# Rows of maxima first on the sync queue, w2 in 512 KB loads, and maxima seven steps ahead of the scores

## The chip, the cores and the metric

One Trainium2 chip, all 8 of its cores. The batch of 32 sequences is split by 4 per core (NB = 4 tiles of 128 rows), and the cores don't talk to each other. The time is the device time of the slowest core in microseconds (us); the median of the runs counts. On a core five engines work side by side, each through its own instructions in order: TensorE (PE), VectorE (DVE), ScalarE (ACT), GpSimd (POOL), and SyncE (SP), which here does nothing but issue DMAs and wait for their conditions.

## What is computed

A decoder layer in three parts, each followed by a residual sum and a layer norm:

```python
x = _layernorm(x + _L0_attn_ref(x, L0_attn_Wq, L0_attn_Wk, L0_attn_Wv, L0_attn_Wo), axis=-1)
x = _layernorm(x + _L0_xattn_ref(x, ctx_2048, ctx_2048, L0_xattn_gamma), axis=-1)
x = _layernorm(x + _L0_ffn_ref(x, L0_ffn_w1, L0_ffn_b1, L0_ffn_ln_g, L0_ffn_ln_b, L0_ffn_w2, L0_ffn_b2), axis=-1)
```

The first is causal self attention with rotary positions, 16 heads, width 512. The second is cross attention over the feature axis, with 8 heads: scores of 512 x 512 per head, a softmax, and a product with the context. The third has two products with ternary weights (512 to 2048 and back), whose inputs are rounded to 8 bits; the weights are clipped at their mean magnitude and rounded inside the kernel.

## The kernel before

The kernel has three stages, and on every engine the code of one stage runs into that of the next.

**Self attention** (names with a_), tile by tile. `norm_x1` on DVE gives x1 of a tile; POOL splits it into three bf16 parts (`split_x1`), and the sync queue stores them (`store_parts`, `store_x1`) in DRAM.

**Cross attention** (names with b_). `load_stacks(b, g)` loads for tile b and half g (4 heads) nine pieces of the stored parts: the stacks xs and cs. A softmax needs the largest score of each column first, so each score is computed twice. First for the maxima: `first(k)` does the 32 units of tile 0 one by one while self attention ends, `max_unit` on PE and `pair_max` on DVE do the other tiles' in pairs, 16 per tile. When half a tile is reduced, `rows_of_maxima` on DVE makes rows of them, the sync queue writes these under the stack (`store_max(b, g)`, four small DMAs), and only then may PE do the scores with those rows in the product (`score`). Its main loop has 8 steps for each tile: four scores, ACT's exponentials, two pairs of maxima of the next tile, and the products with the context (`products`). The kernel before runs the maxima one whole tile (eight steps) ahead of the scores.

After half a tile the heads are copied and stored (`store_heads`), their denominators are loaded in another layout (`load_den`), DVE does `reciprocals(b)`, and the result is stored and loaded again, spread over the partitions (`store_rden`, and `load_x2`, which loads heads, x1 and rden). The sync queue works all of this in one order, `step(b, load_x2)`.

**Feed forward** (names with c_). During the cross attention POOL quantises w1 and then w2, 1 MB at a time (`clip`, `round`), each chunk of w2 being loaded by POOL into the place of the chunk of w1 that is done. Then it issues the loads of ln_g, ln_b and b2 (`vectors`) and starts with the tiles: `residual(b)` waits for all three loads of `load_x2(b)`, `x2_rstd(b)` for DVE's statistics. During tile 3 of the cross attention PE already does the transposes and the first product of tile 0 (`early` on PE), for which DVE does `x2_tile(0)`, and `x2_tile(1)` at step 2. The rest is in `finish`. In it DVE does `x2_tile(2)` first, behind the copy of the last heads and the transposed tile 1, and then the last reciprocals (`rest`).

## Time and profile before

| | |
|---|---|
| runs | 302.21, 305.44, 305.41 us, median 305.41 |
| profiled execution | 308.03 us, span of the slowest core 306.2 us |
| spans of cores 0 to 7 | 294.7, 300.1, 299.3, 306.2, 296.8, 299.2, 290.8, 299.9 |
| granted TensorE clock, cores 0 to 7 | 0.898, 0.894, 0.836, 0.823, 0.917, 0.902, 0.903, 0.896 |
| busy on core 3 | PE 80%, DVE 69%, ACT 61%, POOL 60% |
| stages on core 3 | self attention to about 122 us, cross attention 125 to 234, feed forward to the end |

The page profiles the slowest core, 3. Busy shares are means over stages; what a change is worth is read from the waits: which engine stands idle, and what released it.

### The profile page before, as it was taken

To read this page: it belongs to the slowest core of one execution; us is meant where nothing else is said; L and a number is where in the kernel's file an instruction comes from. 1 tells how busy PE (TensorE), PEld (TensorE's weight loads), DVE (VectorE), ACT (ScalarE), POOL (GpSimd) and SP (SyncE) were. 2 spreads that over 40 slices of the span, in tenths; PEclk is the share of its full clock that TensorE was granted. 3 is DMA by queue.
4 is the path that set the end of the run, shared out by engine and by line. 5 is a ranking of instruction groups with operands and counts; after the bars stand their busy time and mean duration, and the time that the engine had idled before them with its cause. 6 is when DMAs were issued, how large, how long until landed. Compare 5 with 4: busy or idle time off the path is not lost.

```text
span 306.2 us, 4046 instructions; the slowest of 8 cores (290.8 to 306.2 us)
## 1 busy us (share of the span) xinstructions
PE 244.8 (80%) x1302; PEld 116.0 (38%) x1302; DVE 211.7 (69%) x301; ACT 185.8 (61%) x371; POOL 184.3 (60%) x198
## 2 busy tenths in 40 slices
PE   0574998999986987699999799999997581974492
PEld 0452786878854532222222122222222230431250
DVE  0375575657869799778788567797332896998873
ACT  1462459588578600466676546677788979697310
POOL 4948095577932342042999699981624878785821
PEclk9998788888885677588888868899999877877988
DMA  6995104809679676016396948348222300000011
GB/s 109 332 339 213 36 0 120 295 19 328 199 153 287 202 178 186 18 47 162 69 256 182 269 161 166 111 110 305 87 86 76 93 15 1 1 2 0 0 68 68
DMA packets 18981, 40.96 MB, mean 134 GB/s; under 512 B 5904, under 2 KB 9296, under 8 KB 16784
## 3 DMA queue, kind: packets, MB, share of 16 engines
q1 hardware_dynamic: 18016, 34.16, 39.1%
q0 software_dynamic: 944, 6.55, 6.7%
q8 instruction: 10, 0.16, 0.2%
q14 instruction: 11, 0.09, 0.1%
HBM read 33.20 MB, written 7.41 MB: 133 GB/s over the span
## 4 chain that ended last, share of the span: by engine, by line
PE 40%; SPq 15%; DMA 14%; DVE 10%; POOL 10%; issue 6%; ACT 3%; POOLq 0%; DVEq 0%; ACTq 0%
PE bank L1132 7%; PE sums L1117 7%; SPq L859 6%; PE bank L607 6%; PE wide L1102 5%; DMA scratch_x_part<-a_x_part 4%; DVE b_smax L1028 3%; SPq L202 3%; DMA stage<-in_wvT 3%; PE sums L1897 3%; DMA b_den<-scratch_heads 3%; DMA scratch_heads<-b_heads 2%; PE wide L658 2%; SPq L867 1%; PE wide L667 1%
## 5 line engine op out<-in xcount | busy, mean ns | idle before, releaser
L982 ACT ACTIVATE b_prob<-bank 128x512 f32<-128x512 f32 x128 | 70.8, 601 | 49.1 <-PE bank L1132 49.0
L1028 DVE TENSOR_REDUCE b_smax<-wide 128x2 f32<-128x1024 f32 x48 | 56.3, 1218 | 16.3 <-PE wide L1102 16.3
L1132 PE MATMUL bank<-b_xs,b_cs 98*128 98x512 bf16 x128 | 48.1, 431 | 4.0 <-DMA b_xs<-b_max_rows 3.4
L1117 PE MATMUL sums<-b_prob,b_vT 128*32 128x512 f32 x256 | 38.7, 680 | 0.2 <-ACT b_heads L973 0.2
L1102 PE MATMUL wide<-b_cs,b_xs 96*128 96x512 bf16 x96 | 34.1, 442 | 2.6 <-DVE b_smax L1028 2.6
L1132 PEld LDWEIGHTS bank<-b_xs,b_cs 98*128 98x128 bf16 x128 | 10.6, 103 | 44.6 <-ACT b_prob L982 25.3
L387 ACT ACTIVATE a_prob<-wide,a_neg_max 128x128 f32<-128x128 f32 x64 | 22.6, 402 | 4.2 <-DVE a_neg_max L491 4.2
L607 PE MATMUL bank<-a_w_hi,a_xT_hi 128*128 128x512 f32 x48 | 15.6, 453 | 11.7 <-ACT a_w_hi L348 11.7
L1859 PE MATMUL wide<-c_w,c_xqT 128*128 128x512 bf16 x64 | 18.6, 446 | 4.4 <-ACT stage L1611 1.9
L1015 DVE TENSOR_REDUCE b_smax<-bank 128x1 f32<-128x512 f32 x32 | 20.2, 683 | 1.9 <-PE bank L1090 1.9
L280 POOL TENSOR_TENSOR a_q_sin<-a_q_raw,a_sin 128x256 f32<-128x256 f32 x8 | 9.1, 1156 | 17.6 <-ACT a_q_raw L355 17.6
L1102 PEld LDWEIGHTS wide<-b_cs,b_xs 96*128 96x128 bf16 x96 | 10.2, 110 | 19.0 <-issue 11.6
L491 DVE TENSOR_REDUCE a_neg_max<-wide 128x4 f32<-128x512 f32 x16 | 10.1, 684 | 10.4 <-PE wide L658 10.4
L440 ACT ACTIVATE a_magnitude<-stage 128x1024 bf16<-128x1024 f32 x16 | 16.9, 1056 | 0.6
L1090 PE MATMUL bank<-b_cs,b_xs 96*128 96x512 bf16 x32 | 15.1, 503 | 1.8 <-ACT a_v L363 1.0
L1388 POOL TENSOR_SCALAR stage<-stage,w_mean,w_neg_mean 128x2048 f32<-128x2048 f32 x8 | 16.3, 2034 | 0.2
L1397 POOL TENSOR_SCALAR stage<-stage,w_scale 128x2048 f32<-128x2048 f32 x8 | 15.9, 1982 | 0.8
L607 PE MATMUL bank<-a_w_lo,a_xT_hi 128*128 128x512 f32 x48 | 14.7, 433 | 1.4 <-DVE a_w_lo L460 1.4
L1399 POOL TENSOR_SCALAR c_w<-stage 128x2048 bf16<-128x2048 f32 x8 | 15.2, 1899 | 0.7
L607 PEld LDWEIGHTS bank<-a_w_hi,a_xT_hi 128*128 128x128 f32 x48 | 10.1, 221 | 14.6 <-issue 11.6
L387 ACT ACTIVATION_READ_ACCUMULATOR a_prob<-wide,a_neg_max 128x1 f32 x64 | 15.5, 243 | 0.0
L499 DVE TENSOR_TENSOR a_prob<-a_prob,a_rden 128x512 f32<-128x512 f32 x16 | 15.0, 936 | 0.5
(191 smaller groups left out, 516.5 us busy)
## 6 DMA issues: line engine op xcount, KB each, us to landing
stage<-in_w2T SPq DMA_DIRECT2D x4, 1024.0 KB, 10.3
stage<-in_w1T SPq DMA_DIRECT2D x4, 1024.0 KB, 8.4
stage<-in_w2T POOLq DMA_DIRECT2D x4, 1024.0 KB, 8.3
b_cs<-scratch_c_part SPq DMA_DIRECT2D x48, 64.0 KB, 3.3
scratch_heads<-b_heads SPq DMA_DIRECT2D x8, 256.0 KB, 3.6
scratch_c_part<-a_c_part SPq DMA_DIRECT2D x12, 128.0 KB
scratch_x_part<-a_x_part SPq DMA_DIRECT2D x12, 128.0 KB
b_xs<-scratch_x_part SPq DMA_DIRECT2D x8, 192.0 KB, 3.4
```

The source lines that it names most:

```text
L387: last = act.activation(prob[:, j, c, :], s_ps[j][:, c * P:(c + 1) * P], ACT.Exp, bias=neg_max[:, j, c:c + 1], accum_out=den[:, j, c:c + 1])
L440: act.activation(magnitude[:, :], w_stage[:, at:at + F // 2], ACT.Abs, accum_out=w_abs[:, m, 2 * c + half:2 * c + half + 1]).then_inc(ffn_ ...
L607: last = pe.matmul(out, *products[n], start=(n == 0), stop=(n == len(products) - 1))
L859: sp.dma_start(tile[p][g][XD * band:XD * (band + n), :, :], src[:, XG * g:XG * (g + 1), :]).then_inc(stack_ld[p][g], 16)
L982: act.activation(prob[k % 8][:, :], e_ps[bank_of(UNITS * b + k)][:, :], ACT.Exp, scale=0.25).then_inc(exp_done, 1)
L1015: dve.tensor_reduce(smax[g][:, e, j, qc:qc + 1], e_ps[k % BANKS][:, :], AX.X, ALU.max, negate=True).then_inc(max_done, 1)
L1028: dve.tensor_reduce(smax[g][:, :, j, qc], m_ps[u % 2][:, :, :], AX.X, ALU.max, negate=True).then_inc(max_done, 1)
L1102: last = pe.matmul(m_ps[u % 2][:, e, :], *max_operands(b, slot, qc, e), start=True, stop=True)
L1117: last = pe.matmul(av_ps[2 * XD * h:2 * XD * (h + 1), :], vT[b % 2][:, lc, XG * g + h, :], prob[(XG * n + 2 * j + e) % 8][:, :], start=(lc ...
L1132: pe.matmul(e_ps[bank_of(UNITS * b + 2 * u + e)][:, :], cs[p][g][0:ROWS, 2 * e + j, lc * P:(lc + 1) * P], xs[p][g][0:ROWS, 2 * e + j, :], ...
L1388: pool.tensor_scalar(part, part, w_mean[:, m:m + 1], w_neg_mean[:, m:m + 1], ALU.min, ALU.max).then_inc(w_clipped, 1)
L1859: pe.matmul(h_ps[:, n, :], xqT[b % 2][:, c, :], w1[:, c, n * D:(n + 1) * D], start=(c == 0), stop=False)
```

## The change

It has five parts.

1. Sync queue, end of self attention: the order is written out. The stacks of tile 0 come ahead of the next loads, the rows of maxima (0, 0) go out right behind the last c_part store, and rows (0, 1) ahead of the stacks (1, 1).
2. The maxima run 14 pairs (seven steps) ahead instead of 16. `first` does 28 units, and every pair comes one step later in the main loop; `out_projection` of the last tile is spread over six places instead of twelve.
3. Sync queue, main loop: rows of maxima come ahead of the stacks; the heads' and the denominators' places move, and `store_rden(b - 1)` now stands inside `load_x2`, right ahead of the load that needs it.
4. w2 is loaded in halves of 512 KB, the second half one `clip` later.
5. POOL does `residual(1)` right behind `residual(0)`, ahead of the scales of tile 0; DVE does `x2_tile(2)` at step 7 of tile 3, ahead of the copy of the last heads; `reciprocals(2)` follow step 2.

```diff
-        ffn_at = {1: (0, 1), 2: (2, 3), 3: (4, 5), 4: (6, 7)}
-        for t in range(1, NB + 3):
+        ffn_at = {1: (0, 1), 2: (2, 3), 3: (4, 5)}
+        for t in range(1, NB):
...
+        store_normalised(0)
+        load_stacks(0, 0)
+        load_stacks(0, 1)
+        load_ctx(NB - 1)
+        load_x(NB - 2)
+        store_parts(NB - 2, "c_part", c_split, c_part, cpart_st)
+        load_ffn(6)
+        load_ffn(7)
+        store_normalised(1)
+        store_parts(NB - 1, "c_part", c_split, c_part, cpart_st)
+        store_max(0, 0)
+        load_x(NB - 1)
+        load_stacks(1, 0)
+        store_normalised(NB - 2)
+        store_max(0, 1)
+        load_stacks(1, 1)
+        store_normalised(NB - 1)
...
-    FIRST = UNITS
-    TOTAL_AT = 20
+    AHEAD = 14
+    FIRST = 2 * AHEAD
+    TOTAL_AT = 22
...
         def step(b, load_x2):
             if b > 0:
                 store_max(b, 1)
+                if b + 1 < NB:
+                    load_stacks(b + 1, 1)
                 store_heads(b - 1, 1)
-                load_den(b - 1)
             if b + 1 < NB:
                 load_cT(b + 1)
-            if b + 2 < NB:
-                load_stacks(b + 2, 0)
+            if b > 0:
+                load_den(b - 1)
+            else:
+                weights["of"].load_b1_rows(sp)
             if b == NB - 1:
                 load_x2(b - 1, lambda: store_rden(b - 1))
             if b + 1 < NB:
                 store_max(b + 1, 0)
+            if b + 2 < NB:
+                load_stacks(b + 2, 0)
+            store_heads(b, 0)
             if 0 < b < NB - 1:
-                store_rden(b - 1)
-            store_heads(b, 0)
-            if b + 2 < NB:
-                load_stacks(b + 2, 1)
-            if 0 < b < NB - 1:
-                load_x2(b - 1, lambda: None)
+                load_x2(b - 1, lambda: store_rden(b - 1))
...
                         weights["of"].clip(pool, b, c)
+                        if KC * b + c in range(1, KC + 1):
+                            weights["of"].load_w2(pool, KC * b + c - 1, 1)
                         weights["of"].round(pool, b, c)
...
-                    if b + 1 < NB:
-                        max_unit(b + 1, 2 * n + j)
+                    if PAIRS * b + 2 * n + j + AHEAD < PAIRS * NB:
+                        max_unit(PAIRS * b + 2 * n + j + AHEAD)
...
             if m == 0:
-                pool.wait_ge(w_done, n + 1)
-                pool.dma_start(part, t_in["w2T"][:, c * F:(c + 1) * F]).then_inc(w_ld[c], 16)
+                self.load_w2(pool, c, 0)
+
+        def load_w2(self, pool, c, half):
+
+            pool.wait_ge(w_done, c + 1)
+            cols = slice(c * F + half * F // 2, c * F + (half + 1) * F // 2)
+            pool.dma_start(stage[:, cols], t_in["w2T"][:, cols]).then_inc(w_ld[c], 16)
...
         def early():
             residual(0)
+            residual(1)
...
-            x2_tile(1)
+            x2_rstd(1)
...
             elif n == 2:
                 xq_transposed(0)
                 x2_tile(1)
+            elif n == 7:
+                x2_tile(2)
 
         def finish():
             xq_transposed(1)
-            x2_tile(2)
             rest()
```

On the sync queue, at the end of self attention, the kernel before has these rows (x and c parts are the stores of a tile, b_max_rows the rows of maxima of tile 0, first g = 0, then g = 1):

```order
L208 DMA a_x<-in_x 128x512 [waits sum_done]
L202 DMA scratch_c_part<-a_c_part 8x16x512 [waits a_c_split]
L202 DMA scratch_c_part<-a_c_part 8x16x512 x2
L202 DMA scratch_x_part<-a_x_part 8x16x512 [waits a_x1_split]
L202 DMA scratch_x_part<-a_x_part 8x16x512 x2
L213 DMA scratch_x<-a_x 128x512 [waits a_x1_done]
L867 DMA b_xs<-b_max_rows 2x16x32 [waits neg_done]
L867 DMA b_xs<-b_max_rows 2x16x32 x3
L867 DMA b_xs<-b_max_rows 2x16x32 [waits neg_done]
L867 DMA b_xs<-b_max_rows 2x16x32 x3
```

The same place in the changed kernel:

```order
L202 DMA scratch_c_part<-a_c_part 8x16x512 [waits a_c_split]
L202 DMA scratch_c_part<-a_c_part 8x16x512 x2
L880 DMA b_xs<-b_max_rows 2x16x32 [waits neg_done]
L880 DMA b_xs<-b_max_rows 2x16x32 x3
L208 DMA a_x<-in_x 128x512 [waits sum_done]
L872 DMA b_xs<-scratch_x_part 48x2048 [waits cpart_st,part_st,b_ones_done]
L872 DMA b_xs<-scratch_x_part 32x2048
L872 DMA b_xs<-scratch_x_part 16x2048
L872 DMA b_cs<-scratch_c_part 16x2048 x6
L202 DMA scratch_x_part<-a_x_part 8x16x512 [waits a_x1_split]
```

The rows of maxima of g = 0 moved from behind the stores of x1 of tile 2 to ahead of them.

On POOL, behind the quantised weights, the kernel before has (c_x<-c_head_rden and the c_x behind it are one `residual`, c_up_var is the first operation of `x2_rstd`):

```order
L1328 DMA c_ln_b<-in_ln_b 128x2048
L1329 DMA c_b<-in_b 128x512
L1442 TENSOR_TENSOR c_x<-c_head_rden 128x512 [waits c_up_ld0]
L1444 TENSOR_TENSOR c_x<-c_x 128x512 [waits c_heads_scaled]
L1451 TENSOR_SCALAR c_up_var<-c_up_mv 128x1 [waits c_up_stat]
L1453 TENSOR_TENSOR c_up_rstd<-c_up_var,c_neg_half 128x1 [waits c_up_var_done]
```

and the changed kernel:

```order
L1346 DMA c_ln_b<-in_ln_b 128x2048
L1347 DMA c_b<-in_b 128x512
L1465 TENSOR_TENSOR c_x<-c_head_rden 128x512 [waits c_up_ld0]
L1467 TENSOR_TENSOR c_x<-c_x 128x512 [waits c_heads_scaled]
L1465 TENSOR_TENSOR c_x<-c_head_rden 128x512 [waits c_up_ld1]
L1467 TENSOR_TENSOR c_x<-c_x 128x512 [waits c_heads_scaled]
L1474 TENSOR_SCALAR c_up_var<-c_up_mv 128x1 [waits c_up_stat]
```

The residual of tile 1, which waits for the loads of tile 1 (c_up_ld1), came in between.

On DVE, at the end of the cross attention, the kernel before has (b_heads<-sums is the copy of the last heads, c_up_bn the first operation of `x2_tile`):

```order
L1034 RECIPROCAL b_rcp<-b_den 128x32 [waits b_den_ld]
L1038 TENSOR_SCALAR b_rden<-b_rcp,b_gamma 128x32 [waits rden_st,rden_done]
L1063 COPY b_heads<-sums 128x512 [waits heads_st1,b_av_done]
L1707 TENSOR_SCALAR c_xqT<-bank 128x512 [waits c_undqT_tr]
L1709 CAST c_undqT<-bank 3x128
L1668 BN_STATS c_up_bn<-c_x 128x6 [waits c_x2_sum_done]
```

and the changed kernel:

```order
L1051 RECIPROCAL b_rcp<-b_den 128x32 [waits b_den_ld]
L1055 TENSOR_SCALAR b_rden<-b_rcp,b_gamma 128x32 [waits rden_st,rden_done]
L1687 BN_STATS c_up_bn<-c_x 128x6 [waits c_x2_sum_done]
L1690 BN_AGGR c_up_mv<-c_up_bn 128x2 [waits c_up_stat]
L1695 TENSOR_SCALAR c_x<-c_x,c_up_mv,c_up_rstd 128x512 [waits c_up_rstd_done]
```

The eight operations of tile 2 moved from behind the copy to ahead of it.

## Rows read from the trace of the kernel before

**Rows 1.** The page, part 4: shares of the chain that ended last, by engine.
```profile
PE 40%; SPq 15%; DMA 14%; DVE 10%; POOL 10%; issue 6%; ACT 3%; POOLq 0%; DVEq 0%; ACTq 0%
```
**Rows 2.** Cores: span and mean granted TensorE clock.
```profile
core 3: 306.2 us, clock 0.823
```
**Rows 3.** Timeline of core 3, PE: start us, us, engine, line, operation, [idle before].
```profile
125.07 1.01 PE L1132 MATMUL bank<-b_xs,b_cs 98*128 98x512 bf16 x2 [3.45 <-DMA b_xs<-b_max_rows]
```
**Rows 4.** Timeline of core 3, DVE, around the first maxima's end.
```profile
117.47 5.45 DVE L1015 TENSOR_REDUCE b_smax<-bank 128x1 f32<-128x512 f32 x9
122.96 0.17 DVE L1000 CAST b_max_part<-b_smax 128x16 bf16<-128x16 f32 x1
...
127.07 2.41 DVE L1028 TENSOR_REDUCE b_smax<-wide 128x2 f32<-128x1024 f32 x2 [1.61 <-PE wide L1102]
```
**Rows 5.** Timeline of core 3, sync queue, from 117 to 143.
```profile
117.62 2.79 SPq L202 DMA_DIRECT2D scratch_x_part<-a_x_part  x3
...
121.09 5.31 SPq L867 DMA_DIRECT2D b_xs<-b_max_rows  x8
...
136.06 0.58 SPq L213 DMA_DIRECT2D scratch_x<-a_x  x1
...
142.59 2.72 SPq L859 DMA_DIRECT2D b_cs<-scratch_c_part  x6
```
**Rows 6.** Timeline of core 3, PE, in the attention's main loop.
```profile
168.65 1.26 PE L1117 MATMUL sums<-b_prob,b_vT 128*32 128x512 f32 x8
172.05 1.26 PE L1117 MATMUL sums<-b_prob,b_vT 128*32 128x512 f32 x8
...
182.70 1.26 PE L1117 MATMUL sums<-b_prob,b_vT 128*32 128x512 f32 x8
...
216.26 0.40 PE L1844 MATMUL wide<-c_ident_b,c_x_rnd 128*128 128x128 bf16 x4 [0.70 <-DVE c_x_rnd L1699]
```
**Rows 7.** Timeline of core 3, DVE, from 174 to 241.
```profile
174.23 0.35 DVE L1034 RECIPROCAL b_rcp<-b_den 128x32 f32<-128x32 f32 x1 [3.16 <-DMA b_den<-scratch_heads]
...
219.77 0.69 DVE L1668 BATCH_NORM_STATS2 c_up_bn<-c_x 128x6 f32<-128x512 f32 x1 [2.23 <-POOL c_x L1444]
...
233.95 0.69 DVE L1063 COPY b_heads<-sums 128x512 f32<-128x512 f32 x1 [8.50 <-PE sums L1117]
...
240.11 0.35 DVE L1034 RECIPROCAL b_rcp<-b_den 128x32 f32<-128x32 f32 x1
```
**Rows 8.** Timeline of core 3, sync queue, from 161 to 214.
```profile
161.92 4.78 SPq L882 DMA_DIRECT2D b_den<-scratch_heads  x2
...
203.10 0.33 SPq L887 DMA_DIRECT2D scratch_rden<-b_rden  x1
...
213.23 0.64 SPq L1422 DMA_DIRECT2D c_head_rden<-scratch_rden  x1
```
**Rows 9.** Timeline of core 3, POOL, from 175 to 249.
```profile
175.92 0.61 POOL L945 TENSOR_SCALAR b_vT<-b_cT_in 128x512 f32<-128x512 f32 x1 [2.64 <-DMA b_cT_in<-in_ctxT]
...
201.41 0.58 POOL L1327 DMA_DIRECT2D c_ln_g<-in_ln_g  x1
...
212.26 0.19 POOL L1451 TENSOR_SCALAR c_up_var<-c_up_mv 128x1 f32<-128x1 f32 x1 [6.56 <-DVE c_up_mv L1671]
...
217.11 1.28 POOL L1442 TENSOR_TENSOR c_x<-c_head_rden 128x512 f32<-128x512 f32 x1 [0.31 <-DMA c_head_rden<-scratch_rden]
...
231.78 1.28 POOL L1442 TENSOR_TENSOR c_x<-c_head_rden 128x512 f32<-128x512 f32 x1 [6.27 <-DMA c_head_rden<-scratch_rden]
...
246.51 2.18 POOL L1442 TENSOR_TENSOR c_x<-c_head_rden 128x512 f32<-128x512 f32 x1 [1.10 <-DMA c_head_rden<-scratch_rden]
```
**Rows 10.** Timeline of core 0, POOL.
```profile
191.23 0.58 POOL L1327 DMA_DIRECT2D c_ln_g<-in_ln_g  x1
...
206.03 1.26 POOL L1442 TENSOR_TENSOR c_x<-c_head_rden 128x512 f32<-128x512 f32 x1 [1.49 <-DMA c_head_rden<-scratch_rden]
```
**Rows 11.** Timeline of core 1, PE, at the first scores.
```profile
123.12 1.01 PE L1132 MATMUL bank<-b_xs,b_cs 98*128 98x512 bf16 x2 [7.30 <-DMA b_xs<-b_max_rows]
```

More of the change, by code:

```diff
@@ L584, in last_steps @@
             norm_x1(b - 1)
[L585 removed]
+            first(18, 28)
             residual(b)
@@ L736, in last_steps @@
             first(16, 18)
-            for part in range(3 * KC):
+            for part in range(6):
                 first(18 + part, 19 + part)
-                out_projection(b, part, 3 * KC)
-            first(18 + 3 * KC, 32)
+                out_projection(b, part, 6)
+            first(24, 28)
         for t in range(NB):
@@ L821, in late, with maxima @@
         return probs
-    def maxima(b, u=0):
-        return u if b == 0 else UNITS + PAIRS * (b - 1) + u
+    def maxima(p):
+        return 2 * p if p <= AHEAD else AHEAD + p
     def stacks_loaded(b):
@@ L1958, in decoder_layer @@
         weights = {}
-        late, ones, attn = cross_attention(nc, ctx, NB, t_in, {"x_part": x_part, "c_part": c_part, "heads": heads,
+        late, ones, maxima_total, attn = cross_attention(nc, ctx, NB, t_in, {"x_part": x_part, "c_part": c_part, "heads": heads,
                                                             "rden": per_part}, psum, sems, weights)
```

67 lines of the change are left out of this document (29 added, 38 removed).

## The prediction

> **What bounds the kernel now.** The page's list of the chain that ended last is read first: TensorE (PE) holds 40% of it, but the sync queue's issuing 15% and DMA 14% [rows 1]. Core 3 is the slowest, and at the lowest granted clock, 0.823 [rows 2]. All times below are core 3's unless said.
>
> The timeline of PE shows where the cross attention's scores begin: at 125.07, after 3.45 us of waiting for the rows of maxima [rows 3]. VectorE (DVE) ends the last of the first 32 reductions at about 122.9 [rows 4]; the sync queue (SP) turns to the rows of maxima only at 121.09, behind three stores of x_part and one of x1 [rows 5]. From there the attention runs in steps of 3.4 us on PE (products at 168.65 and 172.05 [rows 6]). It loses time once: the products two steps after 172.05 stand at 182.70, 10.65 us for two steps that take 6.8, so 3.85 us; DVE had waited 3.16 us for the denominators of block 0 [rows 7], which SP had issued by 166.70 (161.92 + 4.78) [rows 8] and which came at 174.2. At the other end, x2 of tile 0 is ready just in time: PE waits 0.70 us for it at 216.26 [rows 6]. The last heads are copied at 233.95, and from the reciprocals at 240.11 [rows 7] the chain of waits goes over two small DMAs to POOL's product at 246.51 [rows 9] and to the end, so what is late there is late at the end.
>
> **Part 1: rows of maxima earlier, and 28 first maxima instead of 32.** Rows of g = 0 are now stored behind the c_part store of tile 3, so they land long before they are needed. DVE's nine reductions take 5.45 us [rows 4], 0.605 us each; four fewer end at 122.9 - 2.4 = 120.5. PE has 12 products of the output projection to place between ten maxima instead of fourteen, which about fills the same time. Scores begin at 120.5 instead of 125.07: **-4.6 us**. The most it could give is this; if PE is the slower one, some 0.6 us less. The four maxima come back as two pair reductions, and all pairs come one step later: step 24 (the first of block 3) now has two pairs of its own. There DVE's x2 tile 0 begins one step of 3.4 us later against PE, which itself loses only about 1 us by the step's four extra matmuls: about **+2.4** of the 4.6 are given back at PE's transposes of x2 even if all else goes well.
>
> **Part 2: sync queue of the attention.** The rows of maxima of (b, g) are final one step later than before, 3.4 us, and now go ahead of the nine loads of the stacks. What is queued behind them: stacks, heads, denominators. Four rows of maxima cost 2.7 us of issue (half of 5.31 [rows 5]). The denominators of block 0 now come behind rows (1,1), the stacks (2,1) and the heads: step 8 begins at 120.5 + 0.6 + 8 x 3.4 = 148.3, its two reductions and the rows of maxima are done 4.2 us later (4.4 in step 0 [rows 4]), plus 2.7, nine loads at 4.1 (six take 2.72 [rows 5]), one store: 160; the second denominator load waits for the heads to land and is issued near 164.5, 2.2 us sooner than now. DVE will ask for it at 174.23 - 3.16 - 4.6 = 166.5. Landing took 7.5 us after the issue [rows 7, 8], with 1 MB loads of w2 around; the load of rden, after them, took 3.9 (213.23 to 217.11 [rows 8, 9]). So the stall of 3.85 us becomes anything from 0 to 6; halves of w2 halve what a small DMA meets at once, and I take 5 us to landing, which leaves about the stall of now: **0**, bounds -3.85 and +2.2.
>
> **Part 3: w2 in halves.** Four more DMA issues on POOL. The nearest row, an issue of ln_g, is 0.58 us [rows 9]: 4 x (0.58 + 0.1) = +2.7 us of POOL. POOL's wait of 2.64 us for cT at 175.92 goes, as that load is now ahead of the stacks: -2.6. POOL's start hangs on the last x1 store, 136.06 + 0.58 now [rows 5]. After: 120.5 + 4.4 (two pair reductions, 127.07 + 2.41 against 125.07 [rows 4]) + 0.6 + 2.7 (rows of maxima) + 4.1 (stacks) + 2.6 (the four stores) = 134.9 to 135.2 against 136.64, so some -1.4. ln_g is issued at 201.41 [rows 9] - 1.4 - 2.6 + 2.7 = **200.1**. Nothing waits for this yet; POOL idles 6.56 us before 212.26 today.
>
> **Part 4: POOL's second residual ahead of the scale of tile 0.** This is the edit that decides. Today POOL does residual(0), then x2_rstd(0) at 212.26, as soon as DVE has the statistics. Now residual(1) stands between them, and it needs the load of rden(1). That load is late today: residual(1) starts at 217.11, still waiting for it 0.31 us [rows 9], 15.7 us after ln_g's issue. On core 0, 206.03 against 191.23 [rows 10]: 14.8 us, also waiting. The small store of rden(1), issued at 203.10, keeps SP until 213.23 [rows 8], 10 us for 16 KB, because it runs with 2.25 MB of ln_g, ln_b and b2. Will it get ahead of them? Its issue moves earlier by the attention's 4.6 us, but later by the step that rows (3,0) are later (3.4) and by the two loads now put ahead of it (1.3): 202 to 203, or 198 if the stall of part 2 goes. ln_g is issued at 200.1. So the race is lost as today. The Trainium skill, "DMA: Bandwidth & Descriptors", section "Queues, rings and completion order", has each DMA engine go round robin between queues, packet by packet. By even turns the 16 KB would not need 10 us, so the row speaks against it here; the sum would be +3.3 by the rule (rival B) and +8.2 by the rows.
>
> So rden(1) is in at 200.1 + 15.2 (between 14.8 and 15.7) = 215.3; POOL's two operations are 1.28 us each [rows 9], 2.6 us; x2_rstd(0) at 217.9 instead of 212.26: **+5.6**. Behind it wait DVE's norm of tile 0, and PE, which stands in its order at the transposes of x2(0): 216.26 becomes 221.9, while its own work would let it be there near 211 to 214. Part 1's gain is gone, and this is 5.6 beyond.
>
> DVE's statistics of tile 1 waited 2.23 us for residual(1) at 219.77 [rows 7]; that wait goes: +3.4 for the reciprocals of block 2 and for residual(2), 231.78 [rows 9] + 3.4 = 235.2.
>
> **Part 5: x2 tile 2 ahead of the last heads.** Today DVE copies the heads at 233.95, then tile 2 while the denominators travel. After: residual(2) ends at 235.2 + 2.6, tile 2 takes 5.1 us (today it fills most of 234.64 to 240.11 [rows 7]) = 242.9; PE's attention ended near 239.5 and waits. The copy comes **9.0 us** later than 233.95 and takes 0.7. Behind it go two DMAs one after the other, the heads and their denominators; today they fit into the 5.5 us from 234.64 to 240.11 under tile 2, and now nothing covers them. They take at most 5.5 then, and not much less, being two with an issue each; I take 4.7 us, an estimate. Reciprocals at 248.3 instead of 240.11: **+8.2**. From there the chain is as it was.
>
> **Sum.** Against the span 306.2 (the run took 308.03): -4.6 + 0 (part 2), all swallowed by a gate at +5.6, then -2.2 and +4.8 (copy and travel uncovered) = +8.2, span 314.4. The profiled run is 2.6 us above the median of 305.41, so I say 305.41 + 8.2 = 313.6.
>
> **Rivals.**
> A, the forecast: the gate of rden(1). 0.58. With the bounds of landing (214.8 to 217.1), a lower clock of PE after its long wait (the wait of 3.16 us today cost 3.85) and half of part 5: 309 to 318.
> B, the queues share evenly: the store of rden(1) at 202 takes 3.9 us as the load at 213.23 did to 217.11, the load the same: 210. x2_rstd(0) at 212.9, +0.6; then -2.2, copy at 238.0, reciprocals at 243.4: +3.3, 308. For it: DMA packets of both queues do run side by side; against it: two cores with 14.8 and 15.7, and the 10 us of part 4. Even turns are what the Trainium skill's section named in part 4 states. 0.15.
> C, faster: rden(1) is ahead of ln_g. That decides at 196: the store must leave 4 us (3.9, as above) before 200.1, so the attention must be 7 us earlier at step 20, the 4.6 and most of the 3.85. Then tile 2 is on time too within 2 us: 305.41 - 4 = 301.5. For it: core 1 waits 7.30 us for the first rows of maxima [rows 11] and so gains more than core 3 there; against it: the slowest core sets the time, and it is one at a low clock, whose 20 steps alone take 68 us from 120.5. 0.20.
> D, the change does no good in the queue: rows one step later make PE wait at steps 8, 12 or 16 (some 4 us), which comes on top of A only where the gate is not the later one: 309 to 312, 0.07.
>
> **Numbers.** Within 1% is about what a measurement of this kernel can tell from no change: 302.4 to 308.5. Faster is C and a little of B with a small stall: 0.22. Same is most of B and a weak A: 0.18. Slower, A and D: 0.60. The likeliest case has 309 to 318; the range reaches down to C, 301.5 to 318.
>
> **What would show it.** Right: PE idle 7 to 10 us ahead of the transposes of x2(0) in step 26, released by POOL's scale, and POOL waiting at residual(1) for c_head_rden; scores from about 120.5; DVE's copy of the heads near 243; reciprocals of block 3 waiting for b_den. Wrong: rden(1) landing under 10 us after ln_g is issued; the copy of the heads before 236; a stall at step 13 gone and the attention 8 us earlier at step 20.

## The result and the profile after

The changed kernel took 317.3 us in the median (316.02 to 317.92) beside 305.2 for the kernel before, a ratio of 1.0427 with a 95% interval of 1.0344 to 1.0511. In a second set, with the last experiments, it was 1.0425 (1.0342 to 1.0509). On the 305.41 of the forecast that is 318.4, so **+13.0 us where +8.2 were forecast**: the sign was right, the size too small, and the time lies just above the range of 301.5 to 318 (the raw median of 317.3 is just inside it). Where a run below has no interval, too few undisturbed executions stood beside each other and its medians give only a direction; as cores granted a clock of 0.80 to 0.84, which some executions have and others don't, take about 5 us longer in the kernel before, the median span of a run's cores at 0.865 or more is given beside it.

The view by core, span and mean granted clock, first of the kernel before, then of the changed one (profiled run 316.83 us):

```profile
core 0: 294.7 us, clock 0.898
core 1: 300.1 us, clock 0.894
...
core 7: 299.9 us, clock 0.896
```

```profile
core 0: 312.5 us, clock 0.879
core 1: 314.1 us, clock 0.878
...
core 3: 311.1 us, clock 0.876
...
core 7: 315.0 us, clock 0.884
```

Core 3, from which the forecast argued, was the slowest before, at the lowest clock [rows 2]; it rose by 4.9 us only, with a clock 0.05 higher. Core 2, the other one with a low clock before (0.836), rose by 4.5; the six others rose by 11.6 to 17.8, and four of them overtook core 3. So the two kernels are compared on core 7, at nearly the same clock in both. The page's shares of the chain that ended last have turned from PE to DMA against [rows 1]:

```profile
DMA 23%; PE 21%; DVE 17%; POOL 15%; SPq 12%; issue 6%; ACT 4%; POOLq 0%; DVEq 0%
```

Timeline of POOL on core 7 in the kernel before (start us, us, engine, line, operation, [idle before]): the scale of tile 0, then the residual of tile 1.

```profile
194.76 0.58 POOL L1327 DMA_DIRECT2D c_ln_g<-in_ln_g  x1
...
205.61 0.19 POOL L1451 TENSOR_SCALAR c_up_var<-c_up_mv 128x1 f32<-128x1 f32 x1 [6.56 <-DVE c_up_mv L1671]
...
210.12 1.27 POOL L1442 TENSOR_TENSOR c_x<-c_head_rden 128x512 f32<-128x512 f32 x1
```

The same in the changed kernel, and behind it the line of PE's timeline at the transposes of x2(0):

```profile
196.11 0.58 POOL L1345 DMA_DIRECT2D c_ln_g<-in_ln_g  x1
...
215.31 1.26 POOL L1465 TENSOR_TENSOR c_x<-c_head_rden 128x512 f32<-128x512 f32 x1 [14.92 <-DMA c_head_rden<-scratch_rden]
216.65 1.26 POOL L1467 TENSOR_TENSOR c_x<-c_x 128x512 f32<-128x512 f32 x1
218.00 0.19 POOL L1474 TENSOR_SCALAR c_up_var<-c_up_mv 128x1 f32<-128x1 f32 x1
```

```profile
222.00 0.61 PE L1864 MATMUL wide<-c_ident_b,c_x_rnd 128*128 128x128 bf16 x4 [8.78 <-DVE c_x_rnd L1718]
```

This is the gate of part 4: the scale of tile 0 stands behind a residual that waits 14.92 us for rden(1), and PE waits for the scale. It is on all eight cores (4.33 us on core 3, 12.01 on core 1).

| core 7 | before | changed | |
|---|---|---|---|
| first scores | 121.11 | 118.22 | -2.9 |
| DVE's statistics of tile 0 | 204.44 | 211.15 | +6.7 |
| POOL's scale of tile 0 | 205.61 | 218.00 | +12.4 |
| PE's transposes of x2(0) | 209.60 | 222.00 | +12.4 |
| copy of the last heads | 227.29 | 242.50 | +15.2 |
| reciprocals of block 3 | 233.46 | 247.39 | +13.9 |
| POOL's last residual | 239.96 | 255.20 | +15.2 |
| span | 299.9 | 315.0 | +15.1 |

The second line is where the forecast went wrong: the statistics hang on the last pairs of maxima and not on the gate. The forecast had these pairs one step later (2.84 us on this core), which the sooner start would about make up for; they are 6.7 us late. Of the 12.4 us of the scale, half is thus lost inside the attention (it could have started at about 212.2) and 5.8 are the gate's. PE's timeline of the changed kernel shows where, its four longer waits in the attention:

```profile
143.92 0.60 PE L1150 MATMUL bank<-b_xs,b_cs 98*128 98x512 bf16 x2 [2.05 <-DMA b_xs<-b_max_rows]
...
149.57 0.93 PE L1120 MATMUL wide<-b_cs,b_xs 96*128 96x512 bf16 x2 [2.20 <-DMA b_cs<-scratch_c_part]
...
168.64 0.60 PE L1120 MATMUL wide<-b_cs,b_xs 96*128 96x512 bf16 x2 [2.28 <-DVE b_smax L1043]
...
196.79 0.61 PE L1120 MATMUL wide<-b_cs,b_xs 96*128 96x512 bf16 x2 [1.86 <-DVE b_smax L1043]
```

Waits for rows of maxima at step 8 (1.6 to 2.1 us) and for stacks just behind (1.7 to 3.8) are in the same places on all eight cores. The kernel before had on core 7 one longer wait than any of these:

```profile
177.39 1.03 PE L1132 MATMUL bank<-b_xs,b_cs 98*128 98x512 bf16 x2 [6.04 <-DMA b_xs<-b_max_rows]
```

The changed kernel is rid of it. Taken by the products with the context, step for step, the changed kernel is 3.0 us ahead at first, 4.7 behind just before that wait, 3.1 ahead behind it, and 4.3 behind at the last of these steps. The last wait of the four costs more than its 1.86 us. Busy time by stretch on core 7 of the changed kernel (busy and count of PE, PEld, DVE, ACT, POOL; then the granted clock, the DMA share, GB/s), and behind it one such stretch of the kernel before:

```profile
190.00:194.00 4.00, 4.00 (x27) 0.93 (x24) 3.90 (x5) 3.28 (x8) 3.82 (x3) 1.00 0.55 165
194.00:197.00 3.00, 1.14 (x7) 0.23 (x4) 2.49 (x5) 1.48 (x3) 3.00 (x4) 1.00 0.03 4
197.00:200.00 3.00, 2.69 (x10) 0.59 (x12) 3.00 (x3) 1.18 (x2) 2.91 (x4) 0.58 0.31 93
200.00:203.00 3.00, 3.00 (x13) 0.73 (x6) 0.22 (x1) 1.10 (x3) 0.40 (x1) 0.50 1.01 316
203.00:206.00 3.00, 3.00 (x13) 0.51 (x11) 2.45 (x2) 1.20 (x2) 0.00 (x0) 0.50 0.97 330
206.00:208.00 2.00, 2.00 (x9) 0.53 (x5) 0.00 (x0) 0.79 (x2) 0.00 (x0) 0.57 0.90 305
208.00:212.00 4.00, 3.71 (x21) 0.94 (x23) 3.55 (x7) 3.11 (x7) 0.00 (x0) 1.00 0.32 90
```

```profile
198.00:207.00 9.00, 8.18 (x45) 2.00 (x43) 7.06 (x11) 6.70 (x14) 2.13 (x4) 1.00 0.87 324
```

After the wait PE ran at a granted clock of 0.50 to 0.58 (1.2 GHz) until about 208, with 13 matmuls in 3 us where 4 us held 27 before it. Nine microseconds at half clock do the work of 4.5, so by this estimate the wait of 1.86 us cost over 6. The products bear it out: the four steps from 193.32 took 18.3 us, the same four before 11.3.

So the account of core 7 is 6.6 us from the attention, 5.8 from the gate, 2.8 at half clock behind PE's 8.78 us (the copy is 15.2 late, the transposes 12.4), less 1.3 from the copy to the reciprocals, and 1.2 behind them: 15.1.

### The profile page after: what moved, and what is told of

Read it like the earlier page. It is cut to its first block, busy times and chain, and to the rows that moved or that the text cites. A ratio compares the mean times of both kernels' runs of the same rounds, so it can differ in the third digit from the quotient of the medians.

```text
span 315.0 us, 4048 instructions; the slowest of 8 cores (303.8 to 315.0 us)
## 1 busy us (share of the span) xinstructions
PE 235.1 (75%) x1302; PEld 109.8 (35%) x1302; DVE 214.0 (68%) x299; ACT 185.4 (59%) x371; POOL 186.0 (59%) x202
## 4 chain that ended last, share of the span: by engine, by line
DMA 23%; PE 21%; DVE 17%; POOL 15%; SPq 12%; issue 6%; ACT 4%; POOLq 0%; DVEq 0%
DMA scratch_rden<-b_rden 4%; DVE b_smax L1043 4%; DVE b_smax L1029 4%; PE sums L1135 4%; DMA stage<-in_wvT 4%; PE bank L1150 3%; SPq L872 3%; PE wide L1879 3%; SPq L880 3%; DMA scratch_heads<-b_heads 3%; DMA c_head_rden<-scratch_rden 3%; DMA scratch_c_part<-a_c_part 3%; DMA scratch_x_part<-a_x_part 2%; DMA b_den<-scratch_heads 2%; SPq L202 2%
## 5 line engine op out<-in xcount | busy, mean ns | idle before, releaser
L1043 DVE TENSOR_REDUCE b_smax<-wide 128x2 f32<-128x1024 f32 x50 | 58.7, 1219 | 17.0 <-PE wide L1120 16.8
L1150 PE MATMUL bank<-b_xs,b_cs 98*128 98x512 bf16 x128 | 47.3, 421 | 4.0 <-DMA b_xs<-b_max_rows 2.0
L1120 PE MATMUL wide<-b_cs,b_xs 96*128 96x512 bf16 x100 | 33.3, 417 | 8.7 <-DVE b_smax L1043 5.9
L1135 PE MATMUL sums<-b_prob,b_vT 128*32 128x512 f32 x256 | 38.0, 669 | 0.2 <-ACT b_heads L987 0.2
L619 PE MATMUL bank<-a_w_hi,a_xT_hi 128*128 128x512 f32 x48 | 15.6, 454 | 12.7 <-ACT a_w_hi L360 11.6
L1879 PE MATMUL wide<-c_w,c_xqT 128*128 128x512 bf16 x64 | 19.6, 465 | 4.6 <-ACT c_h_act L1630 2.1
L1029 DVE TENSOR_REDUCE b_smax<-bank 128x1 f32<-128x512 f32 x28 | 17.6, 683 | 2.9 <-PE bank L1107 2.9
L1465 POOL TENSOR_TENSOR c_x<-c_head_rden 128x512 f32<-128x512 f32 x4 | 5.7, 1435 | 21.5 <-DMA c_head_rden<-scratch_rden 21.5
L503 DVE TENSOR_REDUCE a_neg_max<-wide 128x4 f32<-128x512 f32 x16 | 10.1, 685 | 8.8 <-PE wide L670 8.7
L619 PEld LDWEIGHTS bank<-a_w_hi,a_xT_hi 128*128 128x128 f32 x48 | 10.1, 220 | 16.1 <-issue 11.6
L1417 POOL TENSOR_SCALAR c_w<-stage 128x2048 bf16<-128x2048 f32 x8 | 15.2, 1901 | 0.7
L511 DVE TENSOR_TENSOR a_prob<-a_prob,a_rden 128x512 f32<-128x512 f32 x16 | 15.2, 949 | 0.5
L399 ACT ACTIVATION_READ_ACCUMULATOR a_prob<-wide,a_neg_max 128x1 f32 x64 | 15.5, 242 | 0.0
```

Source lines behind the costliest of these rows:

```text
L399: last = act.activation(prob[:, j, c, :], s_ps[j][:, c * P:(c + 1) * P], ACT.Exp, bias=neg_max[:, j, c:c + 1], accum_out=den[:, j, c:c + 1])
L619: last = pe.matmul(out, *products[n], start=(n == 0), stop=(n == len(products) - 1))
L1029: dve.tensor_reduce(smax[g][:, e, j, qc:qc + 1], e_ps[k % BANKS][:, :], AX.X, ALU.max, negate=True).then_inc(max_done, 1)
L1043: dve.tensor_reduce(smax[g][:, :, j, qc], m_ps[u % 2][:, :, :], AX.X, ALU.max, negate=True).then_inc(max_done, 1)
L1120: last = pe.matmul(m_ps[u % 2][:, e, :], *max_operands(b, slot, qc, e), start=True, stop=True)
L1135: last = pe.matmul(av_ps[2 * XD * h:2 * XD * (h + 1), :], vT[b % 2][:, lc, XG * g + h, :], prob[(XG * n + 2 * j + e) % 8][:, :], start=(lc ...
```

## The experiments

### The two edits of the end, undone one at a time

`e1` puts POOL's `residual(1)` back behind the scales of tile 0, `e2` puts DVE's `x2_tile(2)` back behind the copy:

```diff
 e1:         def early():
                 residual(0)
-                residual(1)
...
                 up_scale(0)
+                residual(1)
                 x2_rstd(1)
 e2:-            elif n == 7:
-                x2_tile(2)
...
                 xq_transposed(1)
+                x2_tile(2)
                 rest()
```

> The changed kernel with one edit undone: POOL does residual(1) behind the scales of tile 0 again. Theory 1 (the gate decides): in the changed kernel core 7 starts x2_rstd(0) at 218.00, while DVE's statistics of tile 0 end at 212.1; it should start at 212.2, PE's wait of 8.78 us ahead of the transposes of x2(0) shrinks to about 3, and the copy of the last heads (242.50) comes 3 to 6 us sooner, limited by rden(1) which still lands at 215.3 and delays tile 1 and the reciprocals of block 2. The time is 317.3 - 4.5 = about 313 us (311 to 314). Theory 2 (the attention itself is late: stalls of steps 8 to 23 and the half clock behind them; the gate only covers that): the gain is under 1.5 us, 316 or more.

> The changed kernel with one edit undone: DVE does x2_tile(2) behind the copy of the last heads again. Theory 1 (part 5 of the prediction, tile 2 makes the copy late and leaves the travel of the denominators uncovered, 8.2 - 5.6 = 2.6 us or more): the copy comes sooner and the time falls by 2 to 4 us, to 313 to 315. Theory 2 (core 7's trace: the copy at 242.50 waited 0.31 us for PE's last products, so tile 2 costs the copy nothing there; behind the copy tile 2 takes 5.1 us where the denominators travel 4.2): nothing or slower by up to 1.3 us, 317 to 318.6.

Measured: 320.9 and 322.0 us, with 308.7 for the kernel before beside them (ratios of the medians 1.040 and 1.043). Neither gives back over 1% against the changed kernel's 1.0427. In e1 the gate is open, and PE waits 1.3 to 3.1 us at the transposes, but core 7's scale of tile 0 still stands at 220.9 and its statistics at 219.75. This is not the clock of the result, though: nearly all cores of e1 and e2 were granted 0.80 to 0.83, where a step of the attention takes 3.4 us instead of 2.84, and those of the changed kernel 0.87 to 0.91. What each edit is worth in the changed kernel is therefore not shown by these two; both together are worth some 8 us there, as k6 shows below.

### What holds rden(1)

`e3` stores rden(1) ahead of the two 256 KB loads of tile 1, `e4` issues ln_g, ln_b and b2 behind the residuals, `k12` does both:

```diff
 e3:             p = b % 2
+                if b == 1:
+                    store_rden()
                 for g in range(2):
 e4:-                    weights["of"].vectors(pool)
                         early()
+                        weights["of"].vectors(pool)
```

> The changed kernel with the small store of rden(1) ahead of the two 256 KB loads (heads, x1) of tile 1 on the sync queue, as before the change; residual(1) stays early. It asks what holds rden(1): in the changed kernel on core 7 the store is issued at 200.18 and its load at 211.09, 10.9 us later. Theory 1 (ln_g, ln_b and b2, 2.25 MB on POOL's queue, issued at 196.11, hold it): the store goes out at about 197.4 but the load still waits until about 208 or later; residual(1) starts no more than 3 us sooner, 314 to 317 us. Theory 2 (the two loads ahead of it on its own queue hold it): the store takes 4 us, the load goes out by 203, residual(1) starts by 208, PE's wait before the transposes of x2(0) falls under 4 us, and the time to 311 to 313.

> The changed kernel with the loads of ln_g, ln_b and b2 behind residual(0) and residual(1) on POOL instead of ahead of them, so that nothing large runs beside the travel of rden(1). Theory 1 (these 2.25 MB make rden(1) late): the load of rden(1) goes out 4 to 5 us after its store instead of 10.9, residual(1) starts at 207 to 210 on core 7 instead of 215.31, the gate goes, PE's 8.78 us fall to about 3, and the time is 310 to 313. Theory 2 (the small DMAs are late for themselves or for the loads on their own queue): residual(1) stays above 213, 316 us or more.

> The changed kernel with both things that hold rden(1) taken away: its store ahead of the two loads of tile 1 on the sync queue, and ln_g, ln_b and b2 loaded behind residual(1). From the reciprocals of block 1 to residual(1) the changed kernel needs 20.8 us on core 7, with the store first 14.8, with the late vectors 13.0. Theory 1 (two separate causes that add up, 6.0 and 7.8): 7 to 9 us, residual(1) is in before DVE's statistics, PE's wait ahead of the transposes of x2(0) falls under 3 us, ratio 1.02 to 1.03. Theory 2 (one floor, set by other traffic and the chain of two small DMAs): 12 us or more, ratio as with the late vectors alone, 1.034.

Measured: 321.1, 319.1 (before 308.7) and 319.1 (before 307.8). By the medians the whole time moves by 1% at most, but again most cores were at 0.80 to 0.83. The few at 0.865 or more have a median span of 307.6 us in e4 (10 cores) and 305.4 in k12 (14 cores), against 311.2 in the changed kernel. The travel of rden(1) is what these runs show best. Sync queue on core 7 of the changed kernel, of e3, and of k12, each the store of rden(1) and the load that waits for it:

```profile
200.18 0.32 SPq L900 DMA_DIRECT2D scratch_rden<-b_rden  x1
211.09 0.64 SPq L1445 DMA_DIRECT2D c_head_rden<-scratch_rden  x1
```

```profile
197.63 0.67 SPq L900 DMA_DIRECT2D scratch_rden<-b_rden  x1
...
205.12 0.63 SPq L1448 DMA_DIRECT2D c_head_rden<-scratch_rden  x1
```

```profile
204.85 0.43 SPq L900 DMA_DIRECT2D scratch_rden<-b_rden  x1
...
206.81 0.63 SPq L1448 DMA_DIRECT2D c_head_rden<-scratch_rden  x1
```

On this core the 16 KB take 10.9 us behind the two loads and beside the 2.25 MB, 7.5 beside the 2.25 MB alone, and 2.0 with neither. On all eight cores it is 1.9 to 2.0 us with neither (k12), 4.0 to 4.7 behind the two loads alone (e4), 7.7 to 10.1 beside the 2.25 MB alone (in the kernel before, on the four cores where the store leaves behind ln_g), and 7.4 to 13.3 with both (the changed kernel). So both hold the store, and the 2.25 MB more. Theory 1 of k12 holds for the causes: the store falls by 9 us, and `residual(1)` starts before DVE's statistics of tile 0 on all eight cores (213.26 against 213.44 on core 7). But 11.8 us are left on core 7 from the reciprocals (201.5) to residual(1), for the store goes out only at 204.85, behind rows (3,0), and the load after it takes 6.4 us with the two others ahead of it. And PE still waits 4.9 to 6.2 us at the transposes, as residual(1) itself and the three issues of `vectors` now stand between the statistics and the scale (217.57).

### The ends on the kernel before

`k7` makes both edits of the end on the kernel before (with `reciprocals(2)` behind step 2), `k10` the residual's alone, `k11` tile 2's alone. Their diffs are those of part 5 of the change.

> The kernel before with only the two edits of the end made (POOL's residual(1) ahead of x2_rstd(0), DVE's x2_tile(2) at step 7 of tile 3, reciprocals(2) behind step 2). Theory 1 (loss inside the attention): on core 7 rden(1) is in by about 208 to 210 while x2_rstd(0) stands at 205.61, so +2 to +5 us there at most, ratio 1.005 to 1.015. Theory 2 (the gate decides): +8.2 us as forecast, ratio 1.025 to 1.03.

> The kernel before with one edit made: POOL's residual(1) ahead of x2_rstd(0). Theory 1 (the gate, as seen with both end edits: on core 3 x2_rstd(0) at 218.77 against 212.26, PE's transposes at 222.76 after 8.13 us, the last products 7.8 us later): this edit alone gives nearly all of it, +7 to +8 us, ratio 1.022 to 1.027. Theory 2 (both edits are needed, or the part is tile 2's): under +4 us, ratio under 1.013.

> The kernel before with one edit made: DVE's x2_tile(2) at step 7 of tile 3, ahead of the copy of the last heads (and reciprocals(2) behind step 2). Theory 1 (tile 2 waits for rden(2), whose residual ends at 234.4 on core 3; the copy then comes at 240 instead of 233.95 and the denominators travel 4.2 us uncovered): reciprocals of block 3 at 244 to 245 instead of 240.11, +3.6 to +4.6 us, ratio 1.010 to 1.017; with the gate this is not a sum, as PE's end is then as late as tile 2. Theory 2 (free): within 1 us, ratio 0.997 to 1.003.

Measured: k7 a ratio of **1.038** (1.0277 to 1.0484), k10 **1.033** (1.0212 to 1.0448), k11 313.7 against 307.8 us. The residual's place alone costs about 10 us, against 13 for the whole change; theory 1 of k7 falls. Tile 2's costs 5.9 by the medians alone and little on top. The cores at 0.865 or more say the same with smaller sizes: 298.1 us before, 304.5 in k7, 306.0 in k10, 302.4 in k11. On core 3 k7 has the first scores at 125.24, as the kernel before [rows 3], and there the forecast's own numbers can be read. PE's and DVE's timelines:

```profile
222.76 0.61 PE L1851 MATMUL wide<-c_ident_b,c_x_rnd 128*128 128x128 bf16 x4 [8.13 <-DVE c_x_rnd L1705]
```

```profile
243.49 0.68 DVE L1065 COPY b_heads<-sums 128x512 f32<-128x512 f32 x1
...
248.11 0.35 DVE L1034 RECIPROCAL b_rcp<-b_den 128x32 f32<-128x32 f32 x1 [3.42 <-DMA b_den<-scratch_heads]
```

x2_rstd(0) stood at 218.77 (+6.5, forecast +5.6), the copy of the heads at 243.49 (forecast 242.9), the reciprocals at 248.11 (forecast 248.3). PE's granted clock was 0.81 from 222 to 232, where the kernel before had 1.00, and so the +6.5 became +7.8 at PE's last products.

Core by core, k10 shows what decides. On core 4 the load of rden(1) left 2.2 us ahead of ln_g, on core 0 only 0.1 us. For each, the sync queue's load of rden(1), POOL's issue of ln_g and the residual of tile 1, core 4 first:

```profile
192.88 0.64 SPq L1422 DMA_DIRECT2D c_head_rden<-scratch_rden  x1
195.07 0.58 POOL L1327 DMA_DIRECT2D c_ln_g<-in_ln_g  x1
199.33 1.27 POOL L1442 TENSOR_TENSOR c_x<-c_head_rden 128x512 f32<-128x512 f32 x1
```

```profile
195.07 0.64 SPq L1422 DMA_DIRECT2D c_head_rden<-scratch_rden  x1
195.19 0.58 POOL L1327 DMA_DIRECT2D c_ln_g<-in_ln_g  x1
208.68 1.26 POOL L1442 TENSOR_TENSOR c_x<-c_head_rden 128x512 f32<-128x512 f32 x1 [9.19 <-DMA c_head_rden<-scratch_rden]
```

Core 4 has no wait there and a span of 299.0 us, the other seven 304.8 to 315.3. In k7 the same holds for cores 5 and 6: they win the race, with spans of 297.3 and 296.8, and the six others take 309.0 to 315.3.

### The attention: seven steps, and the queue's order

`k8` and its repeat `m1` are the kernel before with the early queue order alone. `m2` adds the halves of w2 (with them the output projection in six pieces and `reciprocals(2)` behind step 2), `m3` the seven steps to that, `k6` is the changed kernel with both ends undone (so m3 with the main loop's new order), `k9` is k6 with the b1 rows back behind step 0, `k5` the changed kernel with 16 pairs ahead.

```diff
 k5:-    AHEAD = 14
+    AHEAD = 16
 k9:             if b > 0:
                     load_den(b - 1)
-                else:
-                    weights["of"].load_b1_rows(sp)
...
                 step(b, load_x2)
+                if b == 0:
+                    weights["of"].load_b1_rows(sp)
```

> The kernel before with only the sync queue's order at the end of self attention as changed (rows of maxima (0,0) behind the last c_part store, rows (0,1) ahead of the stacks (1,1)); everything else as before, 32 first maxima. Part 1 of the prediction: the first scores come 2 to 4 us sooner, and all of it reaches the end unless a later stall takes it: ratio 0.985 to 0.995. Rival: the first scores are sooner, but the stall of block 0's denominators or of rows (2,0) takes it back: ratio 0.997 to 1.003.

> The kernel before with only the sync queue's order at the end of self attention as changed, once more and longer, as it is the one part that did not lose (medians 305.88 against 307.26). If part 1 of the prediction is worth its 4.6 us at the end, the ratio is about 0.985; if a later stall takes it, 0.995 to 1.003.

> The kernel with the early queue order, and w2 in 512 KB halves as changed (reciprocals(2) behind step 2 of tile 3, output projection of the last tile in six pieces); 16 pairs ahead, the main loop's queue order and both ends as before. Theory 1 (the loss left when the ends are undone comes from the main loop's queue order and the seven steps): ratio 0.98 to 0.995, as without halves. Theory 2 (four more transfers of w2 on POOL's queue hold the small ones): 1.00 or more.

> As the version with the early queue order and the halves, and the maxima 14 pairs ahead; the main loop's queue order and both ends as before. Theory 1 (seven steps ahead make the rows of maxima late in the queue, as they are final one step, 2.84 us, later): PE waits for rows at steps 8, 12 or 16 by 2 to 5 us each, ratio 1.00 to 1.02. Theory 2 (seven steps cost nothing by themselves, the changed order does): 0.98 to 0.995.

> The changed kernel with one edit undone: the maxima run 16 pairs (eight steps) ahead again and 32 units are done first; queue order and ends stay as changed. Theory 1 (the time is lost between steps 8 and 23: rows and stacks that come late, the reciprocals right behind the rows of maxima, each wait of about 2 us followed by a stretch at half the granted clock, as 198 to 207 us on core 7 at 0.50): rows are final one step sooner, the stalls at steps 8 and 20 go, and the time against the kernel before falls from a ratio of 1.043 to 1.01 to 1.025. Theory 2 (the gate of rden(1) at the end decides and absorbs anything gained before it): rden(1) is unchanged, the ratio stays 1.035 to 1.045.

> The changed kernel with both edits of the end undone (residual(1) behind the scales of tile 0, x2_tile(2) behind the copy of the last heads); the queue's orders, the halves of w2 and the seven steps stay. Theory 1 (loss inside the attention, steps 8 to 23): little comes back, ratio to the kernel before 1.03 to 1.04. Theory 2 (the gate and part 5 decide, as the prediction had it): the ratio falls to 1.01 or less.

> The changed kernel with both edits of the end undone and the three small loads of b1's rows back behind the whole of step 0 on the sync queue. In the changed kernel on core 7 the rows of maxima (1,0) are final at 134.6, but the queue stands at the b1 rows until 140.01, and the stalls of 2.05 (rows, step 8) and 2.20 us (stacks, step 9) follow. Theory 1 (what is left of the loss with the ends undone comes from this place in the queue): both stalls go, and the ratio to the kernel before falls from the 1.03 of the version with only the ends undone to 1.00 or below. Theory 2 (seven steps and stacks behind the rows cost it by themselves): the stall at step 9 stays within 1 us of what it was, ratio 1.02 or more.

> The changed kernel itself beside the others, as the measure for the experiments that undo one edit of it. Ratio to the kernel before 1.035 to 1.05.

| | what | us, before beside it | ratio (95%) | median span of its cores at 0.865 or more |
|---|---|---|---|---|
| k8 | early queue | 305.9, 307.3 | - | 294.6 (38 cores) |
| m1 | early queue, again | 302.0, 306.3 | 0.9897 (0.9848 to 0.9946) | 295.4 (96) |
| m2 | and halves of w2 | 300.3, 306.3 | 0.9867 (0.9820 to 0.9913) | 294.8 (48) |
| m3 | and seven steps | 307.1, 306.3 | 1.0102 (1.0029 to 1.0175) | 300.1 (32) |
| k6 | and the main loop's order | 316.6, 307.3 | - | 303.4 (32) |
| k9 | k6 with b1 rows late | 316.0, 307.8 | 1.0303 (1.0140 to 1.0466) | 299.4 (22) |
| k5 | changed, 16 pairs ahead | 317.8, 307.3 | 1.0325 (1.0239 to 1.0411) | 311.2 (25) |
| m4 | changed | 317.5, 306.3 | 1.0425 (1.0342 to 1.0509) | 311.6 (28) |

The kernel before has 298.3 in the last column beside m1 to m4 (136 cores), and 297.2 and 298.1 beside the others.

m1 and m2 are part 1 of the forecast at work, and the halves cost nothing. **From m2 to m3 the seven steps cost 2.4%, some 7 us**, and their trace names both ways. The first is the rows at step 8: on core 7 rows (1,0) are final at 133.50, and the sync queue, with all its nine stack loads ahead, issues them from 139.00. PE's wait:

```profile
142.88 0.60 PE L1151 MATMUL bank<-b_xs,b_cs 98*128 98x512 bf16 x2 [2.06 <-DMA b_xs<-b_max_rows]
```

The second is on DVE. With eight steps two reductions lie between the rows of maxima and the reciprocals (in m2 186.65 to 188.88 on core 7); with seven they meet. DVE in m3, core 7:

```profile
186.24 1.23 DVE L1015 CAST b_max_part<-b_smax 128x16 bf16<-128x16 f32 x1
187.51 0.20 DVE L1017 TENSOR_TENSOR b_max_part<-b_smax,b_max_part 128x16 bf16<-128x16 f32 x1
187.75 0.21 DVE L1022 STREAM_TRANSPOSE b_max_rows<-b_max_part 128x32 bf16<-128x32 bf16 x1
187.88 0.31 DVE L1052 RECIPROCAL b_rcp<-b_den 128x32 f32<-128x32 f32 x1
188.23 1.28 DVE L1056 TENSOR_SCALAR b_rden<-b_rcp,b_gamma 128x32 f32<-128x32 f32 x1
189.42 4.61 DVE L1044 TENSOR_REDUCE b_smax<-wide 128x2 f32<-128x1024 f32 x4
```

For 3.2 us (186.24 to 189.42) DVE reduces no pair, PE runs out of free banks and waits 1.64 us, and its clock falls. The same two stretches of m3 and then of m2:

```profile
192.00:195.00 3.00, 3.00 (x13) 0.51 (x12) 2.03 (x2) 0.74 (x2) 3.00 (x4) 0.57 0.64 192
195.00:198.00 3.00, 3.00 (x17) 0.82 (x15) 1.77 (x2) 2.28 (x4) 2.91 (x4) 0.86 0.92 233
```

```profile
192.00:195.00 3.00, 2.73 (x16) 0.68 (x15) 2.82 (x3) 1.89 (x5) 2.91 (x4) 1.00 0.27 89
195.00:198.00 3.00, 3.00 (x17) 0.76 (x15) 2.52 (x3) 2.28 (x5) 2.90 (x5) 1.00 0.85 204
```

The ratio of k9 lies 2% above that of m3, but 12 of the 16 cores behind it were at 0.81 to 0.83, and all of m3's at 0.87 or more. By the last column the main loop's order costs nothing (300.1 to 299.4), and what costs is the b1 rows ahead of the rows of maxima (299.4 to 303.4): on core 7 rows (1,0) go out at 140.01 in the changed kernel and at 137.95 in k9, where PE's wait for them at step 8 is gone, though the stacks are still late there by 3.0 us. With the two edits of the end it is then 311.2. In this column the whole change adds up from its parts: -2.9 early queue, -0.6 halves, +5.3 seven steps, -0.7 main loop's order, +4.0 b1 rows, +7.8 both ends, together +12.9, from 298.3 to the 311.2 of the changed kernel's first set (32 cores). These are medians over cores of different executions, without an interval, so a part of 1 us is not told from nothing.

k5 has no wait for the rows at step 8, but 4.6 to 7.5 us for stacks on all eight cores (6.0 to 7.5 on cores 0, 3 and 7), and its cores take as long as the changed kernel's: rows ahead of the stacks in the queue doesn't go with eight steps.

### The race of rden(1) against ln_g

In m2 the attention is early enough for the store of rden(1) to go out at 190.33, 4.5 us ahead of ln_g at 194.85, with its load at 192.66. `n1` makes the residual's edit on m2, `n2` tile 2's too.

> The version with the early queue order and the halves (16 pairs ahead, main loop's order as before, ratio 0.987), and residual(1) ahead of x2_rstd(0) added. In that version on core 7 the store of rden(1) goes out at 190.33 and its load at 192.66, 2.3 us later, both ahead of ln_g at 194.85; in the kernel before the store had 7.7 us and came behind ln_g. Theory 1 (what decides is whether rden(1) is ahead of ln_g, ln_b and b2): residual(1) starts right behind residual(0), PE waits under 2 us more ahead of the transposes of x2(0), ratio within 0.005 of 0.987. Theory 2 (the place of residual(1) costs by itself, about 12 us from the reciprocals, whatever runs beside it): x2_rstd(0) is 3 to 5 us later and the ratio 1.00 to 1.01.

> As the version with the early queue order, the halves and residual(1) early, and x2_tile(2) ahead of the copy of the last heads added. Theory 1 (tile 2 costs by rden(2) and the uncovered travel of the denominators, as it did alone on the kernel before, 5.9 us): 3 to 6 us more than without it. Theory 2 (with rden early all is in time): within 1.5 us of the version without it.

Measured: n1 **0.9951** (0.9898 to 1.0003), n2 309.8 us against 307.5; cores at 0.865 or more 299.3 us in n1 and 298.6 in n2, so tile 2's place costs nothing there that is seen. POOL on core 3 in n1:

```profile
201.69 1.32 POOL L1468 TENSOR_TENSOR c_x<-c_x 128x512 f32<-128x512 f32 x1
202.97 1.26 POOL L1466 TENSOR_TENSOR c_x<-c_head_rden 128x512 f32<-128x512 f32 x1
204.31 1.28 POOL L1468 TENSOR_TENSOR c_x<-c_x 128x512 f32<-128x512 f32 x1
205.68 0.19 POOL L1475 TENSOR_SCALAR c_up_var<-c_up_mv 128x1 f32<-128x1 f32 x1
```

The long wait, 14.92 us on core 7 of the changed kernel, is gone: residual(1) follows residual(0) without a wait here, and with at most 1 us on the other cores. What is left is its own 2.6 us ahead of the scale, and PE waits 2.9 to 5.0 us at the transposes, up to 3.3 more than in m2 on seven cores and 1.8 less on core 0. The ratio is 0.8% above m2's, 2.5 us, though the two intervals touch; by the spans of the cores it is 4.5 us (294.8 and 299.3). The same edit costs 8 to 10 us where the race is lost on most cores (k10) and 2.5 to 4.5 where it is won. Theory 1 of n1 holds in its mechanism; its ratio lies 0.003 outside the 0.005 given.

## Why the prediction was right or wrong

**Part 1** (scores 4.6 us sooner) is right in kind. Core 3's first scores came 8.0 us sooner (at 117.04, with a higher clock), core 7's 2.9, and on seven cores PE now waits 1.86 us there for the last reduction and no more for the rows. The early queue alone is worth 1.0% at the end (m1), the best part of the change.

**Part 2** is the step that failed. "The stall of 3.85 us becomes anything from 0 to 6 ... 0" dealt with the denominators only, and there it held on core 3: PE's wait of 2.11 us for it at 176.05 is one of 2.16 at 168.95 in the changed kernel. But rows and stacks that come late at steps 8 and 9 were left to rival D with 0.07, at "some 4 us" in all, and the reciprocals right behind the rows of maxima on DVE were in no term, though the order of the change showed them, nor were the b1 rows that it puts ahead of rows (1,0). The lower clock behind a wait stood only among the bounds of rival A. The runs showed 2.4% for the seven steps alone (m3 against m2, 5.3 us by the cores' spans), some 4 us for the b1 rows (k6 against k9), the statistics of tile 0 on core 7 6.7 us late, and so no gain of part 1 left to swallow. Rival D and A came together: 5.8 us of gate on top of 6.6 of attention on core 7.

**Part 3**: the halves are free, as costed (m2). ln_g was issued at 196.11 on core 7, 1.35 later than before, and on core 3 at 195.26, 6.1 sooner, where the forecast had 1.3 sooner.

**Part 4**: place and mechanism were right. With part 5 it was to cost 8.2 us over the kernel before, and the two ends cost 7.8 (k6 to the changed kernel), but on top of an attention that had lost time instead of gaining it. Two terms were mis-sized besides. rden(1) was to land 15.2 us after ln_g; with the old queue order it does (k7: 14.4 on core 7, 15.6 on core 3), and with the new one it is 14.8 to 19.2 on the eight cores, with a median of 17.4. The new order puts two 256 KB loads ahead of the store; they were charged with their 1.3 us of issue, and hold its travel by 2.1 to 2.8 us besides (e4 against k12). And the +5.6 was worked out on core 3, whose scale of tile 0 came latest of all before (212.26 [rows 9], at the low clock). The cores with an early scale lose most: it stands 9.8 to 15.5 us later on six cores, and 1.4 and 2.3 on cores 2 and 3, whose clock also rose by 0.05 between the two profiles. "The slowest core sets the time" was right, but which core that is was read from the kernel before.

**The sum** fell with that. 8.2 was added to 305.41, with the 2.6 us by which the profiled execution lay above the median taken off as if they stayed. But core 3, at 0.823, was 6.1 us above the next core there, and no core of the changed kernel's profiled execution is at such a clock; that execution (316.83) lies at its median. That the forecast span of 314.4 and the 315.0 of core 7 are close is luck: the terms behind them differ.

**Part 5** did not hold as a term of its own in the whole change. On core 7 the copy waited 0.31 us for PE, so tile 2 made nothing late, and from the copy to the reciprocals 4.9 us pass where 6.2 did. Alone on the kernel before, where PE's end is on time, it does cost: k11, 5.9 us.

**Rivals.** C's condition (rden(1) ahead of ln_g by some 4 us, decided near step 20) is what n1 has, and then the outcome is the one it named, faster or the same. Its claim that this would follow from the change was wrong, as the attention came late. B was wrong in both halves: the store of 16 KB did not take even turns. Beside 2.25 MB it took 7.7 to 10.1 us in the kernel before where it left after ln_g, and on core 7 of the changed kernel, where it took 10.9, the DMA share stood at 0.90 to 1.01 from 200 to 208 us, with 305 to 330 GB/s. The Trainium skill, "DMA: Bandwidth & Descriptors", section "Queues, rings and completion order", has each DMA engine take turns between queues, a packet at a time. Read as even turns, by which the store would be nearly as quick as the 2.0 us of k12, the measurement speaks against it here.
